# Re-ordering five instruction streams of a fused convolution and window-attention block, with new PSUM banks, deeper buffers and one load of each function table per couple of strips

### Which function is being tuned?

```python
# x: (32, 56, 56, 128) float32
x = depthwise_conv3x3(x, kernel_with_centre_tap_0) + x
y = roll(_ln(x, norm1_w, norm1_b), (-3, -3), axis=(1, 2))
win = y.reshape(B, 8, 7, 8, 7, C).transpose(0, 1, 3, 2, 4, 5).reshape(B * 64, 49, C)
q, k, v = split(win @ qkv_w.T)                       # 8 heads of 16
attn = softmax(q @ k.T * 16 ** -0.5 + bias[None] + mask)
out = roll_back((attn @ v) @ proj_w.T + proj_b)
x = x + out
z = _ln(x, norm2_w, norm2_b)
return x + gelu(z @ fc1_w.T + fc1_b, approximate=False) @ fc2_w.T + fc2_b
```

### What was edited?

The streams of all five engines get a new order inside `step(t)`, with the waits that belong to it. The stages have other PSUM banks. `IN` goes from 3 to 5, so that five input strips are asked for ahead of the window mask and the late weights; `X0S`, `X1S` and `QS` grow by one. To make room, set-up tiles share the space of `soft` and `gelu`, and `lnv1` and `lnv2` shrink to a quarter; the three strips in `DIRECT` take their logarithm in `rstd` itself. In a couple ScalarE switches once to the table of GELU and once back to that of logarithm and exponential. In the order before it had a second switch back. The arithmetic of every strip is the same.

```diff
@@ -35,17 +35,17 @@
 CUT = SIDE - SHIFT
 ROWS = [WS + 2] * (PER - 1) + [WS + 4]
 HALO_ROWS = SIDE + 4
-IN = 3
-X0S = 6
+IN = 5
+X0S = 7
 VS = 4
 SOFTS = 2
-X1S = 4
+X1S = 5
 GELUS = 2
 ACCS = 3
 SQS = 2
 RSTDS = 2
 YS = 3
-QS = 2
+QS = 3
 PROBS = 2
 INVS = 2
 ATTNS = 2
@@ -54,13 +54,13 @@
 ROWS_D = 2
 PTS = 1
 DIRECT = (0, 1, 31)
-LATE = 7
+LATE = 0
 TAPS = [(dy, dx) for dy in range(3) for dx in range(3) if (dy, dx) != (1, 1)]
-BANK = {"centre_1": (4, 6,), "variance_1": (3, 0,), "product_v": (5, 0,), "product_q": (0, 1,),
-        "product_k": (6, 3,), "scores": (0, 4,), "transposes_0": (2, 4,), "transposes_1": (5, 4,),
-        "prob_by_v": (2, 4,), "projection": (2, 4,), "centre_2": (6, 4,), "variance_2": (6, 2,),
-        "fc1_0": (6, 6,), "fc1_1": (5, 5,), "fc1_2": (7, 3,), "fc1_3": (3, 4,),
-        "fc2": (7, 1,)}
+BANK = {"centre_1": (6, 5,), "variance_1": (6, 2,), "product_v": (3, 5,), "product_q": (2, 5,),
+        "product_k": (4, 7,), "scores": (1, 4,), "transposes_0": (0, 6,), "transposes_1": (3, 5,),
+        "prob_by_v": (1, 1,), "projection": (7, 1,), "centre_2": (6, 2,), "variance_2": (6, 2,),
+        "fc1_0": (5, 2,), "fc1_1": (7, 5,), "fc1_2": (7, 1,), "fc1_3": (2, 1,),
+        "fc2": (0, 3,)}
 
...
         z = sb("z", [C, ZS, TOK])
         z_r = sb("z_r", [C, ZS, 2, TOK], F32R)
         gelu = sb("gelu", [C, GELUS, HB, TOK])
         y_out = sb("y_out", [C, OUTS, TOK])
+
+        early = soft[:, 0].rearrange("p g t -> p (g t)")
+        feat = early[0:2, 0:6 * REL * REL].rearrange("p (n k) -> p n k", n=6)
+        hidden = soft[:, 1].rearrange("p g t -> p (g t)")[:, 0:2 * REL * REL].rearrange("p (n k) -> p n k", n=2)
+        wqkv, wfc1_ln = gelu[:, 0, 0, 0:3 * C], gelu[:, 1].rearrange("p n t -> p (n t)")[:, 0:HID]
 
...
@@ -357,13 +356,15 @@
             def load(n):
                 if n < IN:
                     return
-                after(sp, conv_done, n - 2)
+                if n % 2 == 1:
+                    after(sp, conv_done, n - 4)
                 load_x(n)
 
             def put_1(n):
                 if n in DIRECT:
                     return
-                sp.wait_ge(root1_ready, n + 1)
...
@@ -399,22 +400,22 @@
                 sp.dma_start(out[i, :, s * TOK:(s + 1) * TOK], y_out[:, n % OUTS, :]).then_inc(y_stored[n % OUTS], 16)
 
             def step(t):
-                on(get_1, 2 * (t - 3) + 0)
-                on(put_1, 2 * (t - 3) + 1)
+                on(get_1, 2 * (t - 2) + 0)
                 on(put_2, 2 * (t - 5) + 1)
+                on(put_d, 2 * (t - 4) + 1)
                 on(get_2, 2 * (t - 5) + 1)
-                on(load, 2 * (t - 1) + 1)
-                on(put_d, 2 * (t - 4) + 0)
-                on(get_1, 2 * (t - 3) + 1)
-                on(store, 2 * (t - 8) + 1)
-                on(get_d, 2 * (t - 4) + 0)
-                on(put_d, 2 * (t - 4) + 1)
-                on(store, 2 * (t - 6) + 0)
                 on(get_d, 2 * (t - 4) + 1)
+                on(load, 2 * (t - 0) + 0)
+                on(load, 2 * (t - 0) + 1)
                 on(put_2, 2 * (t - 4) + 0)
                 on(get_2, 2 * (t - 4) + 0)
-                on(put_1, 2 * (t - 2) + 0)
-                on(load, 2 * (t - 0) + 0)
+                on(put_d, 2 * (t - 3) + 0)
+                on(put_1, 2 * (t - 2) + 1)
+                on(store, 2 * (t - 7) + 1)
+                on(get_d, 2 * (t - 3) + 0)
+                on(store, 2 * (t - 6) + 0)
+                on(get_1, 2 * (t - 2) + 1)
+                on(put_1, 2 * (t - 1) + 0)
 
...
@@ -599,8 +602,7 @@
             def exponentials_1(n):
                 if n == 0:
                     act.wait_ge(set_consts, 3)
-                if n % 2 == 1:
-                    act.wait_ge(shifted[1], n + 1)
+                act.wait_ge(shifted[1], n + 1)
                 act.activation(half_of_prob(n, 1), half_of_soft(n, 1), ACT.Exp).then_inc(exp_ready[1], 1)
 
...
@@ -664,50 +668,48 @@
                 act.preload_act_table_set("natural_log_exp_and_others")
 
             def step(t):
-                on(high_2, 2 * (t - 6) + 1)
-                on(gelu_0, 2 * (t - 6) + 0)
-                on(square_1, 2 * (t - 3) + 0)
-                on(gelu_1, 2 * (t - 6) + 0)
-                on(gelu_3, 2 * (t - 6) + 0)
-                on(gelu_2, 2 * (t - 6) + 0)
-                on(gelu_0, 2 * (t - 6) + 1)
-                on(gelu_1, 2 * (t - 6) + 1)
-                on(gelu_2, 2 * (t - 6) + 1)
-                on(gelu_3, 2 * (t - 6) + 1)
-                on(log_exp_set, 2 * (t - 6) + 0)
-                on(exponentials_0, 2 * (t - 5) + 1)
-                on(exponentials_1, 2 * (t - 5) + 1)
-                on(copy_v_even, 2 * (t - 5) + 1)
-                on(copy_prob_t_0, 2 * (t - 5) + 1)
-                on(log_1, 2 * (t - 3) + 0)
-                on(copy_k_even, 2 * (t - 4) + 0)
-                on(copy_k_odd, 2 * (t - 4) + 0)
-                on(copy_q, 2 * (t - 4) + 0)
-                on(high_1, 2 * (t - 4) + 1)
-                on(copy_prob_t_1, 2 * (t - 5) + 1)
-                on(square_2, 2 * (t - 5) + 0)
-                on(log_2, 2 * (t - 5) + 0)
-                on(root_1, 2 * (t - 3) + 0)
-                on(root_2, 2 * (t - 5) + 0)
-                on(log_exp_set, 2 * (t - 5) + 1)
-                on(square_1, 2 * (t - 3) + 1)
-                on(copy_k_even, 2 * (t - 4) + 1)
-                on(copy_k_odd, 2 * (t - 4) + 1)
-                on(gelu_set, 2 * (t - 26) + 1)
-                on(copy_v_even, 2 * (t - 4) + 0)
-                on(copy_q, 2 * (t - 4) + 1)
-                on(log_1, 2 * (t - 3) + 1)
-                on(square_2, 2 * (t - 5) + 1)
                 on(root_1, 2 * (t - 3) + 1)
-                on(log_2, 2 * (t - 5) + 1)
-                on(root_2, 2 * (t - 5) + 1)
                 on(exponentials_0, 2 * (t - 4) + 0)
                 on(exponentials_1, 2 * (t - 4) + 0)
+                on(gelu_set, 2 * (t - 6) + 0)
+                on(square_2, 2 * (t - 5) + 1)
+                on(copy_prob_t_0, 2 * (t - 4) + 0)
+                on(gelu_0, 2 * (t - 6) + 0)
+                on(gelu_2, 2 * (t - 6) + 0)
+                on(copy_prob_t_1, 2 * (t - 4) + 0)
+                on(gelu_3, 2 * (t - 6) + 0)
+                on(gelu_2, 2 * (t - 6) + 1)
+                on(gelu_1, 2 * (t - 6) + 0)
+                on(gelu_1, 2 * (t - 6) + 1)
+                on(gelu_0, 2 * (t - 6) + 1)
+                on(gelu_3, 2 * (t - 6) + 1)
+                on(log_exp_set, 2 * (t - 5) + 0)
+                on(exponentials_1, 2 * (t - 4) + 1)
+                on(square_1, 2 * (t - 2) + 0)
+                on(exponentials_0, 2 * (t - 4) + 1)
+                on(log_1, 2 * (t - 2) + 0)
+                on(log_2, 2 * (t - 5) + 1)
+                on(root_1, 2 * (t - 2) + 0)
                 on(high_2, 2 * (t - 5) + 0)
-                on(copy_prob_t_0, 2 * (t - 4) + 0)
-                on(high_1, 2 * (t - 3) + 0)
-                on(copy_prob_t_1, 2 * (t - 4) + 0)
-                on(gelu_set, 2 * (t - 5) + 0)
+                on(root_2, 2 * (t - 5) + 1)
+                on(copy_v_even, 2 * (t - 4) + 1)
+                on(copy_v_even, 2 * (t - 3) + 0)
+                on(copy_prob_t_0, 2 * (t - 4) + 1)
+                on(copy_k_even, 2 * (t - 3) + 0)
+                on(copy_k_odd, 2 * (t - 3) + 0)
+                on(copy_q, 2 * (t - 3) + 0)
+                on(high_1, 2 * (t - 3) + 1)
+                on(copy_prob_t_1, 2 * (t - 4) + 1)
+                on(square_1, 2 * (t - 2) + 1)
+                on(copy_k_even, 2 * (t - 3) + 1)
+                on(square_2, 2 * (t - 4) + 0)
+                on(copy_k_odd, 2 * (t - 3) + 1)
+                on(copy_q, 2 * (t - 3) + 1)
+                on(log_2, 2 * (t - 4) + 0)
+                on(root_2, 2 * (t - 4) + 0)
+                on(log_1, 2 * (t - 2) + 1)
+                on(high_2, 2 * (t - 5) + 1)
+                on(high_1, 2 * (t - 2) + 0)
 
...
@@ -907,53 +912,50 @@
                                          op0=ALU.add, op1=ALU.add).then_inc(x1_ready, 1)
 
             def residual_2(n):
+                dve.wait_ge(fc2_mm[2], n + 1)
                 landed(dve, y_stored, n - 4)
-                if n % 2 == 0:
-                    dve.wait_ge(fc2_mm[1], n + 1)
-                if n % 2 == 1:
-                    dve.wait_ge(fc2_mm[2], n + 1)
                 dve.scalar_tensor_tensor(out=y_out[:, n % OUTS, :], in0=ps("fc2", n), scalar=b_fc2, in1=x1[:, n % X1S, :],
                                          op0=ALU.add, op1=ALU.add).then_inc(out_ready, 1)
 
             def step(t):
-                on(tap_4, 2 * (t - 4) + 1)
-                on(tap_1, 2 * (t - 3) + 0)
-                on(maxima_1, 2 * (t - 6) + 1)
-                on(copy_v_odd, 2 * (t - 6) + 1)
-                on(residual_2, 2 * (t - 8) + 1)
-                on(tap_5, 2 * (t - 4) + 1)
-                on(attention, 2 * (t - 6) + 0)
-                on(sums_0, 2 * (t - 6) + 1)
-                on(sums_1, 2 * (t - 6) + 1)
```

(156 more changed lines are left out.)

152 lines of the change are left out of this document (71 added, 81 removed).

### Where does the old version spend its time?

The page is one execution under the profiler, slowest core; times in us unless marked ns, Lnnn a source line. Parts: engine busy times, 40 slices in busy tenths (PEclk is TensorE's granted clock), DMA queues, the critical chain, the costliest instruction groups (busy, mean ns, idle before and its releaser), DMA issues.

```text
span 537.5 us, 16586 instructions; the slowest of 8 cores (526.0 to 537.5 us)
## 1 busy us (share of the span) xinstructions
PE 473.5 (88%) x7232; PEld 344.9 (64%) x7232; DVE 467.7 (87%) x683; ACT 396.0 (74%) x705; POOL 261.9 (49%) x208
## 2 busy tenths in 40 slices
PE   8486598899999899898999999998998989999977
PEld 7265467576765667576676867675775757776635
DVE  7799989999989898997999999999999999857511
ACT  3145478688887869686797978786897879896835
POOL 4044555564645536353564556445545555554311
PEclk8589698999999999998999999999999999999979
DMA  5211122132434333223233233321323221212121
GB/s 145 52 54 29 39 57 57 38 81 67 86 71 72 72 90 87 72 60 81 71 85 84 80 90 87 87 72 55 89 87 88 80 60 53 77 51 57 53 85 46
DMA packets 27895, 38.23 MB, mean 71 GB/s; under 512 B 7675, under 2 KB 19374, under 8 KB 27822
## 3 DMA queue, kind: packets, MB, share of 16 engines
q1 hardware_dynamic: 27822, 37.17, 27.1%
HBM read 30.04 MB, written 7.04 MB: 69 GB/s over the span
## 4 chain that ended last, share of the span: by engine, by line
DVE 49%; PE 25%; DMA 16%; issue 6%; POOL 1%; ACT 1%; SPq 1%; DVEq 0%
DVE acc L803 17%; DVE soft L865 7%; DMA inv_wide<-rows_d 6%; DVE den L884 4%; DVE den L880 4%; PE ps_all L1124 3%; DMA out_y<-y_out 3%; DVE x L808 3%; DMA rows_d<-inv_across 3%; DVE acc L800 2%; DVE v L854 2%; PE ps_all L1118 2%; DVE attn L898 2%; PE ps_all L1130 2%; PE ps_all L1030 2%
## 5 line engine op out<-in xcount | busy, mean ns | idle before, releaser
L803 DVE SCALAR_TENSOR_TENSOR acc<-x_in,columns_sb,acc 128x392 f32<-128x392 f32 (+1 forms) x192 | 159.0, 857 | 0.7
L471 POOL TENSOR_TENSOR soft<-soft,neg_max 128x784 f32<-128x784 f32 x32 | 52.2, 1631 | 81.2 <-DVE neg_max L874 81.2
L1030 PE MATMUL ps_all<-late_sb,prob 113*128 113x113 f32 x512 | 64.3, 270 | 16.7 <-DVE soft L865 12.0
L1030 PEld LDWEIGHTS ps_all<-late_sb,prob 113*128 113x128 f32 x512 | 54.4, 145 | 33.7 <-DVE soft L865 20.0
L461 POOL TENSOR_TENSOR y_r<-y,y_r 128x392 fp32r<-128x392 f32 x32 | 40.4, 1264 | 56.1 <-ACT y_r L568 56.1
L865 DVE TENSOR_TENSOR soft<-ps_all,table 128x1568 f32<-128x1568 f32 x32 | 57.2, 1786 | 7.0 <-PE ps_all L1020 6.5
L467 POOL TENSOR_TENSOR soft<-soft,neg_max 128x784 f32<-128x784 f32 x32 | 53.0, 1657 | 13.4 <-DVE neg_max L869 12.5
L479 POOL TENSOR_TENSOR z<-x,rstd 128x392 f32<-128x392 f32 x32 | 33.7, 1052 | 43.6 <-DMA rstd<-rows 43.4
L457 POOL TENSOR_TENSOR y<-x,rstd 128x392 f32<-128x392 f32 x32 | 37.7, 1178 | 30.3 <-DMA rstd<-rows 22.4
L483 POOL TENSOR_TENSOR z_r<-z,z_r 128x392 fp32r<-128x392 f32 x32 | 34.4, 1075 | 33.2 <-ACT z_r L634 33.2
L664 ACT ACT_TABLE_LOAD x32 | 41.1, 1283 | 0.6
(11 more groups left out here) (157 smaller groups left out, 1266.4 us busy)
## 6 DMA issues: line engine op xcount, KB each, us to landing
rstd<-rows SPq DMA_DIRECT2D x58, 196.0 KB, 3.4
inv_wide<-rows_d SPq DMA_DIRECT2D x32, 256.0 KB
x_in<-in_x SPq DMA_DIRECT2D x28, 261.0 KB, 3.7
out_y<-y_out SPq DMA_DIRECT2D x32, 196.0 KB, 2.2
x_in<-in_x SPq DMA_DIRECT2D x4, 319.0 KB, 3.1
rows<-root SPq DMA_DIRECT2D x58, 1.5 KB
late_sb<-in_late SPq DMA_DIRECT2D x1, 640.0 KB, 7.5
rows_d<-inv_across SPq DMA_DIRECT2D x32, 16.0 KB
```

The source lines that it names most:

```text
L471: pool.tensor_tensor(half_of_soft(n, 1), half_of_soft(n, 1), per_row(neg_max, 1), ALU.add).then_inc(shifted[1], 1)
L803: return dve.scalar_tensor_tensor(out=sums, in0=src(dy, dx), scalar=scale, in1=sums, op0=ALU.mult, op1=ALU.add)
L1030: ins = pe.transpose(to[:, p * 128:p * 128 + QUERIES], prob[0:QUERIES, n % PROBS, m:m + 2, :].rearrange("q e k -> q (e k)"), ident[0:QUERI ...
```

### How fast was the old version?

| | before |
|---|---|
| time, median of 3 runs | 541.79 us (536.87 to 542.29) |
| profiled execution: its time | 539.27 us |
| its slowest core: span | 537.5 us (cores: 526.0 to 537.5) |
| PE busy | 473.5 us (88%) |
| DVE busy | 467.7 us (87%) |
| ACT busy | 396.0 us (74%) |
| POOL busy | 261.9 us (49%) |
| mean granted TensorE clock | 0.959 of full speed on the slowest core |
| chain that ended last | DVE 49%, PE 25%, DMA 16%, issue 6% |

### What was predicted before the run?

The prediction took VectorE to bound the kernel away from the ends. Its sum was 541.8 - 9 (VectorE idle time) - 1 (table loads) = 532 us, with start and tail even, 8 times in 10 between 515 and 550.

### What happened to the run time?

The edit cost 1.0% of the run time.

The changed kernel takes 545.47 us (median, 541.73 to 546.4), the kernel before in the same session 539.11 us (536.79 to 542.97). The ratio is 1.0105, with a 95% interval of 1.007 to 1.014: about 1% slower. The profiled execution took 546.40 us, with a span of 544.6 us on its slowest core.

The account below looks back on a forecast made before the run.

Parts of the forecast that it names:

- VectorE sets the pace in the middle: Away from the ends VectorE is the bound, busy 78.2 of 80 us from 340 us; only its idle time can be won.
- The step that failed: Between 100 and 480 us, better queue order and longer GELU distance win a third to a half of idle time: 8 to 11 us.
- The rival of the transfer: Follow-up rival: inverse sums' broadcast lands late, since two input strips are asked for right behind it; no chance given.
- The term of the table loads: ScalarE loses 16 loads of 1.28 us, 20.5 us in all; counts mostly in the tail, about 1 us.
- The tail as unchanged: From 460 us, 77.5 us long: stages no closer and same DRAM round trips, so unchanged, give or take 5 us.
- The start, taken as even: At the start, earlier input strips may save 1 us and may hold mask and late weights back as long.
- The way to the other side: Deeper order lengthens fill and drain, new waits open VectorE gaps (17 us), near 553 us; slower by over 1%: 0.23.

### Why was the prediction wrong?

The prediction was 532 us, 1.8% under the kernel before, with 0.54 for faster by over 1%. Measured were 545.5 us and a ratio of 1.0105 (1.007 to 1.014). The time lies inside the stated range of 515 to 550 us, but it moved the other way. The main cause: in VectorE's new order two short operations of the even strip, the attention product and the copy of the odd heads' values, stand behind two convolution taps, while TensorE's next work needs both. TensorE then idles, and the products behind its gap run at half clock. With these two operations alone moved ahead of the two taps (0.6 and 0.7 us of work each, no other change) the kernel took 538.0 us, a ratio of 0.9937 (0.9887 to 0.9986), 1.7% under the changed kernel by the two ratios.

- **That VectorE sets the pace in the middle: near the truth for the kernel before, and not kept by the change.** VectorE was busy for 354.4 of 380 us between 100 and 480 us before, in the mean of the cores, and for 347.5 us after. But TensorE was busy for 351.3 us before on the slowest core, where VectorE had 355.7, and the prediction gave it no term. From strip 4 to strip 28 a couple of strips took 29.69 us before and 30.66 us after, 11.6 us over 12 couples.
- **The step that failed: that a better order of the queue and more distance between GELU and the exponentials would win a third to a half of VectorE's 20 to 25 us of idle time, 8 to 11 us.** The idle time itself was sized well, 24.3 us on the slowest core. The wait for the storing of the output, 7.6 us, did vanish. But the idle time grew by 7 us in the mean of the cores, since other waits came: 16.4 us for the broadcast of the inverse sums, 7.0 us for the projection, 4.2 us for the scores. The size of a wait before was taken as what a new order could win; the order of both engines against each other, which sets the new waits, was not worked out.
- **How the loss arises.** TensorE idled for 37.5 us ahead of the projection between 100 and 480 us, 3 us in a typical couple, 7.4 us before. VectorE was working on taps meanwhile. Behind that gap the granted clock fell: 0.66 over the 5 us that follow, 0.95 to 0.96 in the middle against 0.99 to 1.00 before, and a pair of passes of the second MLP layer took 1.67 us where it takes 0.93 at full clock. Half a couple later VectorE waited for products of TensorE. With 12 idle products ahead of the projection, which fill the gap and leave VectorE's order alone, the stretch from strip 4 to 28 was 7.9 us shorter (means of the 8 cores, 356.3 against 364.3). The Trainium skill, "TensorE: Matmul & The Clock Gate", section "HAM oscillation — how this bites in real kernels", describes a loop in which each wait sends the array back to half clock and every round pays for it anew; the trace agrees in two couples of three: behind eight of the waits, those of 2.9 us and more, that pair took 1.67 to 1.68 us. Behind the shorter ones, up to 2.4 us, it took 0.93.
- **What made the waits long or short.** The two taps took 1.87 to 2.08 us where GpSimd's normalisation ran beside them for 0.9 us or more, in eight couples, and 1.12 us in three where it hardly did. In seven of the eight TensorE's wait was 2.9 to 3.7 us long with slow products behind it; in the three it was 2.2 to 2.4 us, without. No run tested this link.
- **The share of the clock.** With 12 idle products ahead of the projection, the order left as it was, the clock was 0.99 to 1.00 again and the ratio 1.0038 (0.9999 to 1.0076). Of the 11.7 us that the change had added between strips 4 and 28, 7.9 were gone, but the idle products, which also run where TensorE has no gap, made the tail 5.0 us longer. Moving the two operations took 9.8 us out of the same stretch and nothing was lost in the tail, with the clock at 0.96 to 0.98 only. So the clock carried a large part of the loss. The two are no separate terms of a sum, and the runs don't split them exactly.
- **The rival of the transfer.** The broadcast of the inverse sums was VectorE's longest wait after the change, 16.4 us. With the input strips asked for later it was 0.7 us, and the ratio 1.0147 (1.0091 to 1.0204): the idle time moved to waits for TensorE. It ended last, but did not set the pace.
- **The term of the table loads: its 1 us did not show.** The kernel before without the second load per couple, 20.5 us less on ScalarE, had a ratio of 1.0039 (1.0002 to 1.0077). That fits ScalarE being off the path; why the time was slightly longer is open. The trace has 1283 ns for a load. The Trainium skill, "ScalarE: Activation LUTs", section "What ACT_TABLE_LOAD costs", states about 1283 ns for it, the same.
- **The tail as unchanged: right.** From strip 28 to the end it was 79.3 us before and 78.2 us after, and 78.1 us both times in the mean of the cores.
- **The start, taken as even: mis-sized.** The prediction took about 1 us gained and as much lost. Strip 4 reached the bias table at 98.6 us instead of 101.9, and earlier on all 8 cores (95.3 to 98.6 us against 99.3 to 102.1). Of these 3.4 us, 3.2 us are the one wait of VectorE for an input strip that the kernel before had and the changed one has not; that the prefetch alone removed it was not tested.
- **The way to the other side** was named as gaps on VectorE by new waits, priced at 17 us with the gains lost, near 553 us. That sum does not come out: 541.8 + 17 is 559, and 553 is only 11 us over the kernel before. The direction was right and both sizes too large: 6.4 us were measured (545.5 against 539.1; on the profiled cores 11.6 us more in the middle, 4.5 us less at the ends). That fill and drain cost more did not come true. A strip did take a couple longer, 93 to 97 us from the bias table to its last residual against 63 to 72 (four strips on each of two cores), but the start was shorter and the tail the same. The waits came from the order of VectorE's stream, and one of them also from the new banks: the scores of an even strip now wait for the copy of the values, since both use the same bank.

Open is what of the new order gains: with the two operations moved the kernel is 0.6% under the kernel before. In the mean of its cores the start is 4.4 us shorter, the middle 1.9 us longer and the rest 0.3 us shorter, so the gain lay at the start. Which of banks, buffers and order brought it was not tried apart.

### What carries over to other kernels?

When two engines are both near full, read a new order not by the bound engine's idle time but by pairs: for each short operation that the other engine waits for, what long work stands ahead of it? Two taps ahead of two operations of 0.6 and 0.7 us decided about 1.7% here. A wait that ends last in the profile, such as a transfer, may only be next in line: take it away before its us are counted as gain. And a gap on TensorE can cost more than its length, when the products behind it run slow. Products that nobody uses can fill such a gap, but where TensorE has no gap they cost most of their own time (5.0 us for 5.7 us of them here), so they belong only into the couples that have one.

### What did the runs show of the hardware?

A gap of 2.1 us on TensorE could already be followed by half-speed products (1.67 us instead of 0.93 for a pair of passes of L1221). The length alone did not decide: with the two operations moved, a gap of 2.44 us at 213 us was followed by a pair of 0.93 us, and one of 2.44 us at 334 us by one of 1.68.

Products that nobody uses, put into such gaps, held the granted clock at 0.99 to 1.00 where it had been 0.95 to 0.96. In the tail, where TensorE is busy for 39.57 of 40 us without them, two sets of 2.86 us made the kernel 5.0 us longer.

Two convolution taps on VectorE took 1.12 us together, and 1.87 to 2.08 us where GpSimd's normalisation overlapped with them for 0.9 us or more.

A load of a function table took 1283 ns also where it changed nothing: 16 of the 32 loads at L664 before bring the table that the last load had already brought, and all 32 took 1283 ns.

An input strip took 6.3 us from issue to landing (median) in the changed kernel, where two are asked for right behind the broadcast. It took 4.4 us with the same two asked for later, and 3.7 us in the kernel before, which asks for them apart.
